# First units of a banded and causal attention kernel: first stack, maxima and shift in halves of the heads, loads of 16 rows, second stack's loads behind the first shift

## The diff under test

Unit 0's stack is loaded in two halves of the heads, by SyncE for one row group (r = 0) and by ScalarE for the other (r = 1); its maxima are ordered by those halves, and each half gets its own shift, turned, copied and loaded by itself. All stacks are loaded in pieces of 16 rows, after both high and low parts are stored. Unit 1's parts lie in a place of their own (in SBUF and in DRAM), its stores don't wait for unit 0's stack, and its loads wait for unit 0's first half shift. Unit 1's maxima all lie in iteration 0, two a step from step 4 to step 10; unit 0's last three lie in its steps 0 to 2. Unit 0's values are projected in iteration -2.

```diff
-HIGH_ROWS = ((0, 24), (16, 40))
-LOW_ROWS = (((24, 48),), ((0, 16), (40, 48)))
+LOAD_ROWS = ((0, 16), (16, 32), (32, 48))
...
-STACK_LOADS = 5 * TILES_R * 16
+STACK_LOADS = 2 * len(LOAD_ROWS) * TILES_R * 16
...
+        if u < 2:
+            for m in range(PAIRS[LOCAL]):
+                slot = (0, 4 + m // 2) if u else (-1, m) if m < 7 else (-1, m + 2) if m < 11 else (0, m - 11)
+                table.setdefault(slot, []).append((u, m))
+            continue
...
+def local_maximum(m):
+
+    half, j = m // 7, m % 7
+    if j < 6:
+        g = 2 * half + j % 2
+        return j // 2 + 1, [2 * g, 2 * g + 1]
+    return 0, [4 * half + n for n in range(4)]
...
+HALF_TURNS = {(-1, 8): 0, (0, 3): 1}
+HALF_SPLITS = {(-1, 7): 0, (0, 3): 1}
...
+        if (name, u) in (("shift", 0), ("v", 0)):
+            continue
...
+    if (it, k) == (-2, 2):
+        out.append(("v", 0))
+    if (it, k) in HALF_TURNS:
+        out.append(("half", HALF_TURNS[it, k]))
...
+        second_parts = second_unit[:, 0:PARTS * T].bitcast(BF16).rearrange("p (n s t) -> p n s t", n=PARTS, s=2)
+        second_rest = second_unit[:, PARTS * T:(PARTS + 2) * T].rearrange("p (s t) -> p s t", s=2)
...
-        scratch = nc.dram_tensor("parts_dram", (2, SLOTS, P, T), BF16, kind="Internal").ap()
+        scratch = nc.dram_tensor("parts_dram", (2, 2, SLOTS, P, T), BF16, kind="Internal").ap()
...
+            def load_first_stack():
+
+                sp.wait_ge(stored_high, 32)
+                sp.wait_ge(stored_low, 64)
+                for half, landed in enumerate((first_heads_in, stack_in[0])):
+                    for side in range(2):
+                        for first, last in LOAD_ROWS:
+                            sp.dma_start(first_stack(side, 0, first, last, half), first_rows_of(side, 0, first, last, half)).then_inc(landed, 16)
...
+                if u >= 2:
                     sp.wait_ge(stack_in[(u - 1) % STACKS], ((u - 1) // STACKS + 1) * STACK_LOADS)
                 store(0, high_ready)
                 store(1, middle_ready)
                 store(2, low_ready)
+                if u == 0:
+                    load_first_stack()
+                    return
                 if u >= STACKS:
                     sp.wait_ge(score_filled, BEFORE[u - STACKS + 1])
+                if u == 1:
+                    load_x_t(2)
+                    sp.wait_ge(half_in[0], SHIFT_LOADS)
                 sp.wait_ge(stored_high, (u + 1) * 32)
-                for side in range(2):
-                    load(side, *HIGH_ROWS[side])
                 sp.wait_ge(stored_low, (u + 1) * 64)
                 for side in range(2):
-                    for rows_of_part in LOW_ROWS[side]:
-                        load(side, *rows_of_part)
+                    for first, last in LOAD_ROWS:
+                        load(side, first, last)
...
-                if real(it + 3) and it + 3 >= 2 and layer(it + 3) == LOCAL:
+                if it >= 0 and real(it + 3) and layer(it + 3) == LOCAL:
...
             def high_part(u):
 
                 act.wait_ge(projected, u + 1)
-                if u:
+                if u >= 2:
                     act.wait_ge(stored_high, u * 32)
                     act.wait_ge(stored_low, u * 64)
-                nc.scalar.activation(parts[:, 0, :, :], pair_ps[RING_AT["project", u][0]][:, :, :], ACT.Copy).then_inc(high_ready, 1)
+                nc.scalar.activation(parts_of(u)[:, 0, :, :], pair_ps[RING_AT["project", u][0]][:, :, :], ACT.Copy).then_inc(high_ready, 1)
...
+            def take_half(half):
+
+                act.wait_ge(misc_filled, JOB["half", half])
+                nc.scalar.activation(first_shift_t[half][:, :], misc[0:2 * GS, :], ACT.Copy).then_inc(misc_taken, 1)
+                act.wait_ge(misc_taken, JOB["half", half])
+                for r in range(TILES_R):
+                    act.dma_start(q_st[0][HALF * r + STACK_K:HALF * r + SCORE_K, half * GS // 2:(half + 1) * GS // 2, :],
+                                  first_shift_t[half][GS * r:GS * (r + 1), :]).then_inc(half_in[half], 16)
...
+                    if it == -2 and k == 3:
+                        load_first_stack()
...
+            def split_half(half):
+
+                tops = row_max[0][:, :, :, half * GS // 2:(half + 1) * GS // 2]
+                dve.wait_ge(max_done, 7 * (half + 1))
+                nc.vector.tensor_scalar(first_shift[:, half, :, :, 0, :], tops, -1.0, None, ALU.mult).then_inc(half_hi, 1)
+                dve.wait_ge(half_hi, half + 1)
+                nc.vector.scalar_tensor_tensor(out=first_shift[:, half, :, :, 1, :], in0=tops, scalar=-1.0,
+                                               in1=first_shift[:, half, :, :, 0, :], op0=ALU.mult, op1=ALU.subtract).then_inc(half_lo, 1)
...
+                    if (it, k) in HALF_SPLITS:
+                        split_half(HALF_SPLITS[it, k])
...
+                if u == 0 and k % 7 == 0:
+                    pe.wait_ge(half_in[k // 7], SHIFT_LOADS)
+                    pe.wait_ge(ones_in, 2 * STACKS * 16)
+                if u and k == 0:
+                    pe.wait_ge(shift_in[u % STACKS], shift_loaded(u))
...
+                if u == 0 and m == 0:
+                    pe.wait_ge(first_heads_in, STACK_LOADS)
+                if m == (0 if u else 7):
                     pe.wait_ge(stack_in[u % STACKS], (u // STACKS + 1) * STACK_LOADS)
-                    if u == 0:
-                        pe.wait_ge(masks_cut, 3)
+                if u == 0 and m == 0:
+                    pe.wait_ge(masks_cut, 3)
...
+            def turn_half(half):
+
+                pe.wait_ge(half_lo, half + 1)
+                for t in range(NT):
+                    last = nc.tensor.matmul(misc[0:2 * GS, t * P:(t + 1) * P],
+                                            first_shift[:, half, t, :, :, :].rearrange("p r s g -> p (r s g)"), ident_b[:, :],
...
-                    if it == -1 and ("shift", 0) in jobs_at(it, k):
-                        pe.wait_ge(misc_taken, JOB["shift", 0] - 1)
-                        turn_shift(0)
```

More of the change, by code:

```diff
@@ L266, in build @@
         k_st = [arena[:, 2 * i + 1] for i in range(STACKS)]
+        second_unit = resid[:, :, :, :].rearrange("p b t c -> p (b t c)")
         x_t = [sb(f"x_t{i}", [P, T]) for i in range(2)]
@@ L270, in build, with parts_of, rest_of @@
         rest = sb("rest", [P, 2, T])
+        second_parts = second_unit[:, 0:PARTS * T].bitcast(BF16).rearrange("p (n s t) -> p n s t", n=PARTS, s=2)
+        second_rest = second_unit[:, PARTS * T:(PARTS + 2) * T].rearrange("p (s t) -> p s t", s=2)
+        def parts_of(u):
+            return second_parts if u == 1 else parts
+        def rest_of(u):
+            return second_rest if u == 1 else rest
         v_aug = [sb(f"v_aug{i}", [P, NT, VROW]) for i in range(2)]
@@ L274, in build @@
         shift_t = sb("shift_t", [4 * GS, T], BF16)
+        first_shift = sb("first_shift", [P, 2, NT, TILES_R, 2, GS // 2], BF16)
+        first_shift_t = [sb(f"first_shift_t{i}", [2 * GS, T], BF16) for i in range(2)]
         probs = sb("probs", [P, PROBS, 2 * T])
@@ L365, in build @@
         TILES = B * NT // SHARES
+        first_heads_in = sem("first_heads_in")
         first_weights, weights_in = sem("first_weights"), sem("weights_in")
@@ L384, in build, with shift_loaded @@
         shift_in = [sem(f"shift_in{i}") for i in range(STACKS)]
+        half_in = [sem(f"half_in{i}") for i in range(2)]
+        half_hi, half_lo = sem("half_hi"), sem("half_lo")
+        def shift_loaded(u):
+            return (u // STACKS + (u % STACKS > 0)) * SHIFT_LOADS
         score_filled, exp_done, masked = sem("score_filled"), sem("exp_done"), sem("masked")
@@ L405, in build, with by_row, first_stack, first_rows_of @@
         act_result, dve_result, result_out = sem("act_result"), sem("dve_result"), sem("result_out")
+        def by_row(u, side):
+            return scratch[u % 2, side].rearrange("s (d r g) t -> (s d) r (g t)", d=HD, r=TILES_R)
+        def first_stack(side, r, first, last, half):
+            heads = slice(half * GS // 2, (half + 1) * GS // 2)
+            return (q_st, k_st)[side][0][HALF * r + first:HALF * r + last, heads, :].rearrange("p g t -> p (g t)")
+        def first_rows_of(side, r, first, last, half):
+            return by_row(0, side)[first:last, r, half * GS // 2 * T:(half + 1) * GS // 2 * T]
         def tiles(share):
@@ L462, in store @@
                     for side, slots in ((0, Q_SLOTS), (1, K_SLOTS)):
-                        place = scratch[side, slots[part]].rearrange("s p t -> p s t")
-                        sp.dma_start(place, parts[:, part, side, :].unsqueeze(1).to_broadcast(place.shape)
+                        place = scratch[u % 2, side, slots[part]].rearrange("s p t -> p s t")
+                        sp.dma_start(place, parts_of(u)[:, part, side, :].unsqueeze(1).to_broadcast(place.shape)
                                      ).then_inc(stored_low if part else stored_high, 16)
@@ L468, in load @@
```

(76 more changed lines are left out.)

## The program it belongs to

```python
# layer 1, x: 8 x 512 x 128, 16 heads of 8
q, k, v = split(x @ w_qkv.T)
s = where((j <= i) & (j >= i - 128), q @ k.T * 8 ** -0.5, -inf)
x = layernorm(x + softmax(s) @ v @ w_out.T)
# layer 2
h = layer_norm(x, ln1_g, ln1_b)
q, k, v = split(h @ w_qkv)                     # causal
x_resid = x + softmax(causal(q @ k.T * 8 ** -0.5)) @ v @ w_o
xf = layer_norm(x_resid, ln2_g, ln2_b)
top_w, top_i = top_k(softmax(xf @ w_gate), 2)  # 8 experts, weights made to sum to 1
out = sum_e gate_e * (gelu(xf @ w1[e] + b1[e]) @ w2[e] + b2[e]) + x_resid
x = layernorm(x + out)
```

## Baseline

| what | before |
|---|---|
| median of 3 runs (lowest, highest) | 764.39 us (762.76, 765.46) |
| the profiled execution's own time | 767.89 us |
| its span | 766.1 us |
| busy PE / DVE / ACT / POOL | 628.7 / 575.4 / 461.2 / 423.4 us |
| TensorE busy in the first four fortieths of the span | 3, 5, 6, 7 tenths |
| granted clock in them | 8, 5, 6, 8 tenths of full |
| mean granted clock | 0.942 |

### Profiler output for the unedited kernel

The page is one execution under the profiler, slowest core; times in us unless marked ns, Lnnn a source line. Parts: engine busy times, 40 slices in busy tenths (PEclk is TensorE's granted clock), DMA queues, the critical chain, the costliest instruction groups (busy, mean ns, idle before and its releaser), DMA issues.

```text
span 766.1 us, 20471 instructions
## 1 busy us (share of the span) xinstructions
PE 628.7 (82%) x7679; PEld 383.1 (50%) x7679; DVE 575.4 (75%) x1308; ACT 461.2 (60%) x757; POOL 423.4 (55%) x643
## 2 busy tenths in 40 slices
PE   3567988989988788888889897888878999999860
PEld 1433444444544444344434343444334999999850
DVE  2555678778768888889888988898843788666776
ACT  2035676666676556767666676766767566555424
POOL 5025566677566542434746465556675756754663
PEclk8568999999999999999999999999977999999985
DMA  6745635645724608070716162531102223422605
GB/s 193 187 114 107 167 106 121 171 114 109 174 93 97 164 19 200 24 193 8 199 29 182 46 170 58 150 79 57 38 30 50 66 65 85 102 76 65 208 13 165
DMA packets 57549, 82.22 MB, mean 107 GB/s; under 512 B 7672, under 2 KB 48096, under 8 KB 54380
## 3 DMA queue, kind: packets, MB, share of 16 engines
q1 hardware_dynamic: 53132, 72.45, 37.4%
q0 software_dynamic: 4320, 8.47, 3.7%
HBM read 43.55 MB, written 37.17 MB: 105 GB/s over the span
## 4 chain that ended last, share of the span: by engine, by line
PE 42%; DVE 19%; DMA 12%; issue 9%; ACT 8%; POOL 5%; SPq 4%; ACTq 0%; POOLq 0%; DVEq 0%
PE pair_ps L1606 8%; PE pair_ps L1618 8%; PE side_ps L1457 7%; DMA arena<-parts_dram 7%; PE pair_ps L1478 4%; PE pair_ps L1377 4%; DVE row_max L916 3%; ACT probs L745 3%; SPq L471 3%; DVE row_max L918 2%; POOL rows_dram L662 2%; DMA rows_dram<-rows,row_at 2%; DVE rest L939 2%; DMA arena<-shift_t 2%; PE side_ps L1517 2%
## 5 line engine op out<-in xcount | busy, mean ns | idle before, releaser
L745 ACT ACTIVATE probs<-pair_ps 128x1024 f32<-128x1024 f32 x272 | 275.7, 1021 | 129.8 <-PE pair_ps L1377 127.9
L1457 PE MATMUL side_ps<-probs,v_aug 128*32 128x256 f32 (+3 forms) x2048 | 162.7, 413 | 7.5 <-POOL probs L650 3.0
L1377 PE MATMUL pair_ps<-arena 50*128 50x256 bf16 (+3 forms) x1024 | 108.4, 288 | 27.0 <-DMA arena<-shift_t 7.0
L637 POOL TENSOR_SCALAR_AFFINE_SELECT probs<-probs 128x512 f32<-128x512 f32 x96 | 61.2, 637 | 121.5 <-ACT probs L745 120.5
L871 ACT ACTIVATE arena<-pair_ps,arena 128x128 f32<-128x128 f32 x284 | 80.9, 368 | 63.6 <-PE pair_ps L1606 63.4
L907 DVE TENSOR_REDUCE row_max<-pair_ps 128x4 f32<-128x768 f32 x96 | 89.0, 951 | 29.7 <-PE pair_ps L1411 29.2
L703 POOL DMA_INDIRECT outputs_dram<-arena x71 | 71.3, 1005 | 53.6 <-DVE arena L1262 41.3
L1377 PEld LDWEIGHTS pair_ps<-arena 50*128 50x128 bf16 x1024 | 32.8, 95 | 109.0 <-issue 45.8
L1606 PE MATMUL pair_ps<-arena 128*128 128x128 f32 x568 | 76.9, 279 | 6.8 <-issue 4.3
L916 DVE TENSOR_REDUCE row_max<-pair_ps 128x2 f32<-128x1024 f32 x64 | 76.5, 1220 | 7.8 <-PE pair_ps L1437 7.6
L1457 PEld LDWEIGHTS side_ps<-probs,v_aug 128*32 128x32 f32 x2048 | 48.0, 110 | 61.6 <-issue 37.7
(11 more groups left out here) (177 smaller groups left out, 1044.8 us busy)
## 6 DMA issues: line engine op xcount, KB each, us to landing
arena<-parts_dram SPq DMA_DIRECT2D x96, 192.0 KB
parts_dram<-parts SPq DMA_DIRECT2D x32, 384.0 KB, 3.1
parts_dram<-parts SPq DMA_DIRECT2D x32, 256.0 KB
pack<-in_pack SPq DMA_DIRECT2D x8, 578.0 KB, 10.1
arena<-rows_dram SPq DMA_DIRECT2D x71, 65.0 KB, 1.9
parts_dram<-parts SPq DMA_DIRECT2D x32, 128.0 KB
arena<-parts_dram SPq DMA_DIRECT2D x32, 128.0 KB
x_t<-in_x_t SPq DMA_DIRECT2D x8, 256.0 KB, 9.3
```

What stands on the lines that cost most here:

```text
L745: nc.scalar.activation(probs[:, n % PROBS, :], pair_ps[RING_AT["score", n][0]][:, :, :].rearrange("p b t -> p (b t)"), ACT.Exp, scale=SCAL ...
L1377: last = nc.tensor.matmul(pair[:, r, col:col + width], k_st[u % STACKS][own, gs, j * P:(j + 1) * P], q_st[u % STACKS][own, gs, q0:q0 + wid ...
L1457: last = nc.tensor.matmul(o_ps[c * VHEAD:(c + 1) * VHEAD, q0:q0 + width], v_aug[u % 2][:, j, first:first + VHEAD], probs[:, slot, r * T + ...
```

## On the chip

Change in run time: +3.6%.

The changed kernel takes 791.26 us (median of 10 runs, 786.37 to 800.97) against 763.97 us before (10 runs, 760.91 to 768.43). The ratio is 1.0361, with a 95% interval of 1.0323 to 1.0400: about 27 us slower. The profiled execution took 789.34 us, its span is 787.6 us and its mean granted clock 0.926 (0.942 before).

The account below looks back on a forecast made before the run. TensorE, with VectorE close behind, was taken to bound the kernel from about 75 us; before that the first units wait for transfers and the shift. Step 11 coming 12.5 us earlier gave 764.4 - 12.5, about 752 us, between 747 and 758.

Parts of the forecast that it names:

- a gain held to be nearly certain: Whole kernel: 752 us forecast, chance of faster 0.95, within 0.3% 0.03, slower 0.02.
- After unit 2's stack, hardly any later stack is waited for: Units after unit 2: of 5.3 us of waits, 4.4 are unit 2's; later units' transfers, twelve instead of ten, stay hidden.
- The first half of the stack: Unit 0's start: split over two queues and two halves of the heads, first half at about 21 us instead of 25.2.
- the first score: Unit 0's start: no maximum of unit 1 stands ahead, so it starts at 33 us instead of 45, 12 us earlier.
- unit 1's stack: Unit 1's loads, started behind the first half shift, should land near 43 us, when step 4 of unit 0 needs them.
- unit 2's stack: Unit 2's parts, stored after unit 1's stack, land near 55 to 57 us; it landed at 70.9 before.
- the six maxima more: Unit 0's steps 0 to 10: 21.4 us before, plus six maxima on TensorE at about 0.6 us, bring step 11 to about 58.
- the stall before step 11: TensorE's wait for unit 2's stack in unit 0's steps: 4.4 us before, forecast to go.
- step 11: Step 11 of unit 0: forecast at about 58 us, 12.5 us earlier than 70.97, with the same work from there.
- The way to a slower kernel: 64 KB loads, unit 1's stores and two maxima a step delay units 1 or 2, TensorE longer at half clock: 767 us, chance 0.02.

## Looking back

### Why the prediction was wrong

The prediction was 752 us, with a gain held to be nearly certain; the kernel takes 791.3 us instead of 764.0.

**The main cause.** The change did not only rearrange the first units. It changed how the stacks of all units are loaded: no load before both high and low parts are stored, and pieces of 16 neighbouring rows. With those loads put back from unit 1 on, and the new start kept, the kernel takes 756.7 us; with those loads alone in the old kernel it takes 800.6 us. A unit's projection, parts, stores, stack, maxima, shift and scores are a ring, since the next projection follows the scores, and in the first layer its transfers had less than a microsecond to spare: in the old kernel the stacks of units 3 to 6 landed 0 to 0.9 us before TensorE used them, and those of units 7 and 8 were waited for (0.9 and 1.2 us). From the first store of unit 7 to the first use of its stack, on SyncE's and TensorE's timelines, before:

```profile
193.64 4.38 SPq L464 DMA_DIRECT2D parts_dram<-parts  x6
...
212.70 0.30 PE L1402 MATMUL pair_ps<-window_b,ident_b 64*64 64x256 bf16 x4 [0.90 <-DMA arena<-parts_dram]
```

and after:

```profile
203.65 4.38 SPq L524 DMA_DIRECT2D parts_dram<-parts  x6
...
224.14 0.30 PE L1499 MATMUL pair_ps<-window_b,ident_b 64*64 64x256 bf16 x4 [2.32 <-DMA arena<-parts_dram]
```

That is 19.1 us before and 20.5 after. From first store to landed stack, units 3 to 8 took 17.2 to 19.0 us before and take 20.1 to 21.5 now, and TensorE waits 0.5 to 3.9 us for each of these six stacks in succession.

**"After unit 2's stack, hardly any later stack is waited for", so the later transfers are hidden: this step failed.** Few waits tell that a transfer comes in time, not by how much. For units 3 to 8 it was less than a microsecond; the stacks of units 9 to 15 landed 4.8 to 7.0 us before their use, still land 2.1 to 4.3 us before it, and stayed hidden. The late issue of the loads alone, with the old pieces, costs 27 us (784.1 against 756.7); the pieces of 16 neighbouring rows alone, issued early, cost 9 us (765.8); both together 35 us (791.3). With rows spread over the stack's partitions, and the loads issued late all the same, it takes 756.2 us. So a stack that lands in time again, by an earlier issue or by faster packets, brings the loss back.

**Only part of the loss is TensorE's wait for stacks.** From the shift of unit 1 to that of unit 8 the changed kernel loses 16.8 us (222.9 us instead of 206.1), and TensorE's waits for stacks grow by 12.5 us there (14.6 instead of 2.1). The lower granted clock adds to it. For this stretch the windows (length, then busy time of PE, PEld, DVE, ACT and POOL, granted clock, DMA share, GB/s) are, before and after:

```profile
73.78:279.86 206.08, 179.78 (x2856) 94.52 (x2856) 160.11 (x258) 132.57 (x158) 126.98 (x188) 0.98 0.50 124
```

```profile
71.38:294.29 222.91, 188.60 (x2856) 97.48 (x2855) 160.21 (x258) 132.66 (x158) 127.22 (x188) 0.93 0.57 115
```

The same 2856 matmuls keep TensorE busy for 188.6 us instead of 179.8, at a mean clock of 0.93 instead of 0.98. One case: a wait of 3.4 us ended at 131.84, and the granted clock is at its lower level (1.2 of 2.4 GHz) from 131.0 to 137.9 us. Behind that wait the same four matmuls took 0.43 us, where they took 0.30 behind a wait of 2.0 us:

```profile
131.84 0.43 PE L1499 MATMUL pair_ps<-window_b,ident_b 64*64 64x256 bf16 x4 [3.42 <-DMA arena<-parts_dram]
...
162.73 0.30 PE L1499 MATMUL pair_ps<-window_b,ident_b 64*64 64x256 bf16 x4 [1.98 <-DMA arena<-parts_dram]
```

The 12.5 us of waits and the 8.8 us of busy time come to more than 16.8 us, as other waits of TensorE shrank (from 70 to 260 us those for a shift's load are 2.0 us instead of 4.4).

The units of the second layer lose again, 8.9 of the 21.5 us by which the two profiled executions differ (279.7 us instead of 270.8 from unit 8's shift to unit 15's), and in one iteration above all. Its windows, before and after:

```profile
476.00:516.00 40.00, 34.24 (x405) 16.78 (x401) 34.87 (x76) 27.99 (x37) 22.12 (x38) 1.00 0.42 110
```

```profile
492.00:538.00 46.00, 37.74 (x403) 18.28 (x397) 34.91 (x75) 27.51 (x36) 22.08 (x38) 0.88 0.45 95
```

The chain of the changed kernel in it:

```profile
516.08 9.87 DMA rows_dram<-rows,row_at
...
526.14 0.26 DVE rows L1106
```

GpSimd issues the scatter of the routed rows at the same place as before, but the loads of unit 15's stack are now issued around 511.6 to 517 us, beside its last pieces, and the last one lands 9.9 us after its issue, where it took 7.0 before. VectorE waits 2.6 us for it, and TensorE stands still behind VectorE (3.4 us at the longest). With the old pieces, issued only when all parts are stored, it is the iteration before this one that stretches most, to 47.0 us, where it takes 41.3 with the old loads; there the last scatter lands 9.1 us after its issue, where it took 8.0. In the four iterations that have both transfers the last scatter takes 6.7 to 8.2 us before, 8.3 to 9.9 in the changed kernel and 3.6 to 3.8 with the rows spread; in the two behind them, where no stack is loaded, it takes 2.3 to 2.6 in all three. VectorE's waits for scatters are 1.6, 5.8 and 0 us in all. So the scatter's time goes with the stack loads beside it. How much of the time lost in the second layer is due to that, and how much to the lower clock (0.88 in this iteration instead of 1.00), is not shown; no run took the scatter away.

**The start: the mechanism was right, its size was not.** The first half of the stack was forecast for 21 us and was waited for until 23.05; the first score for 33, it came at 35.33; unit 1's stack for 43, it landed at 48.4. The large miss is unit 2's stack: forecast for 55 to 57 us, landed at 68.5. That term gave 12 to 14 us to the way from the first store to the landed stack. The old trace had 19.5 us for it (stores from 51.45, landed at 70.93), and the changed kernel takes 20.1 (48.44 to 68.52). Taken from 56 us, the miss of 12.5 is 5.4 for the later stack of unit 1, behind which unit 2's parts are stored, and 7.1 for this term. The forecast also let unit 0's steps, and the six maxima more that the change puts among them, fill the time, so that the stall before step 11 would go; it stayed, at 5.4 us. The start is worth 2.4 us at step 11 with the new loads and 6.4 with the old ones (64.53 instead of 70.97), not 12.5 (which by the prediction's own step times, 70.97 less 58, would have been 13); in the whole kernel 7.2 us with the old loads.

**The way to a slower kernel was named in the wrong place.** It had the 64 KB loads and late stacks, but only at the start, at 767 us; the cost lies in the units behind it, from unit 3 on.

### What to carry to other kernels

When a change for the first units also touches a helper that every unit uses, work out what it costs in each of them. A view of waits shows no slack: measure how long before its use each transfer lands, above all when it closes a ring through several engines. A load of few rows should go to partitions spread over the stack rather than to a block of neighbours, and what needs only the first part should be issued before the rest is stored.

### What the runs showed of the hardware

Packets of 8192 bytes from DRAM took 860 ns when a load went to 16 neighbouring partitions, 608 ns with pieces of 24, 16 and 8, and 480 ns when 16 rows went to every third of 48 partitions, with the same 128 KB, number of loads and reads. The share of the 16 engines' span that SyncE's queue took fell from 41.3% to 32.6%.
The spread loads took longer to issue, 7.5 to 9.3 us for twelve where the changed kernel's took 5.4 to 7.5. What that costs was not measured by itself; the kernel was not slower than with the old loads (756.2 against 756.7 us).

With the old pieces, one wait for the low parts moved ahead of all loads cost 27 us (784.1 against 756.7). TensorE then waited for the stacks of units 3 to 8 (9.4 us). Of the 24.5 us between the two profiled executions 14 lie in the second layer's units, although the stacks of units 9 to 15 landed 2.7 to 7.1 us before their use. There the granted clock was lower (0.83 in the worst iteration), and VectorE waited 5.4 us in all for the scatter instead of 0.7.
